# Three-layer feature interaction on one core: product operand held in PSUM, third layer's sums in the bank of the pair sums, and two batch tiles per GpSimd addition

**Profiler page.** One profiled execution on the slowest core, in us unless ns is written; L12 is line 12 of the kernel. 1 busy time (PEld: TensorE's weight loads), 2 busy tenths in 40 slices (PEclk: granted clock), 3 DMA queues, 4 the chain that ended last, 5 costly groups with the idle time before them and its releaser, 6 DMA issues.

```text
span 1194.9 us, 20407 instructions
## 1 busy us (share of the span) xinstructions
PE 1165.6 (98%) x5328; PEld 952.2 (80%) x5328; DVE 1029.4 (86%) x2965; ACT 905.6 (76%) x2958; POOL 983.3 (82%) x912
## 2 busy tenths in 40 slices
PE   4999999999999999999999999999999999999996
PEld 2888888788887888788887888888888788887885
DVE  5999996999879998899979999799996999969972
ACT  4888885788768886788857888588885788857882
POOL 4989996899868997789978899689896899968983
PEclk9999999999999999999999999999999999999998
DMA  8322221122221122221122221122220222202001
GB/s 299 154 86 86 86 84 38 51 86 85 86 83 27 63 86 85 83 85 33 57 86 84 84 85 44 46 85 85 84 85 3 86 86 86 84 12 76 7 1 53
DMA packets 32837, 89.73 MB, mean 75 GB/s; under 512 B 22096, under 2 KB 26448, under 8 KB 28496
## 3 DMA queue, kind: packets, MB, share of 16 engines
q1 hardware_dynamic: 32000, 87.45, 20.3%
q10 hardware_dynamic: 720, 0.98, 0.3%
HBM read 86.84 MB, written 1.57 MB: 74 GB/s over the span
## 4 chain that ended last, share of the span: by engine, by line
PE 93%; DVE 4%; issue 1%; DMA 1%; POOL 1%; ACT 0%; POOLq 0%; ACTq 0%; DVEq 0%
PE y L253 23%; PE y L255 23%; PE y L254 23%; PE r_ps L301 6%; PE pair_ps L290 6%; PE x_ps L253 4%; PE x_ps L255 4%; PE x_ps L254 4%; DVE acc_d L467 2%; DVE z L423 1%; PE x_ps L266 1%; DMA w_b<-w0b 1%; POOL acc_a L541 1%; DVE z_l L436 1%; DVE out L447 0%
## 5 line engine op out<-in xcount | busy, mean ns | idle before, releaser
L541 POOL TENSOR_TENSOR acc_a<-acc_a,prod 128x512 f32<-128x512 f32 x512 | 694.7, 1357 | 131.1 <-ACT prod L361 82.6
L361 ACT ACTIVATE prod<-y,xn 128x128 f32<-128x128 f32 x2048 | 584.7, 374 | 171.8 <-PE y L255 142.7
L467 DVE SCALAR_TENSOR_TENSOR acc_d<-y,xn,acc_d 128x128 f32<-128x128 f32 x2176 | 616.4, 341 | 69.9 <-PE y L255 66.5
L253 PE MATMUL y<-w_h,x_h 128*128 128x512 f32 (+1 forms) x1280 | 534.3, 417 | 2.7 <-DVE x_l L442 1.7
L255 PE MATMUL y<-w_h,x_l 128*128 128x512 f32 (+1 forms) x1280 | 498.2, 389 | 0.0
L254 PE MATMUL y<-w_l,x_h 128*128 128x512 f32 (+1 forms) x1280 | 497.5, 389 | 0.0
L253 PEld LDWEIGHTS y<-w_h,x_h 128*128 128x128 f32 x1280 | 241.3, 189 | 67.7 <-DVE acc_d L467 11.2
L254 PEld LDWEIGHTS y<-w_l,x_h 128*128 128x128 f32 x1280 | 241.9, 189 | 54.8
L255 PEld LDWEIGHTS y<-w_h,x_l 128*128 128x128 f32 x1280 | 240.9, 188 | 50.5
L361 ACT ACTIVATE acc_a<-y,xn 128x128 f32<-128x128 f32 x512 | 146.6, 370 | 34.3 <-PE y L255 28.9
L423 DVE TENSOR_TENSOR z<-xa 128x512 f32<-128x512 f32 x189 | 171.2, 906 | 0.2
(11 more groups left out here) (34 smaller groups left out, 518.8 us busy)
## 6 DMA issues: line engine op xcount, KB each, us to landing
xa<-x_all SPq DMA_DIRECT2D x31, 2304.0 KB, 8.6
diag<-x_row SPq DMA_DIRECT2D x256, 10.0 KB, 2.0
xn<-x_row SPq DMA_DIRECT2D x32, 80.0 KB, 8.0
w_s<-w SPq DMA_DIRECT2D x1, 2496.0 KB, 14.4
pair<-w SPq DMA_DIRECT2D x9, 256.0 KB, 15.4
out<-out SPq DMA_DIRECT2D x3, 512.0 KB, 2.6
xa<-x_all SPq DMA_DIRECT2D x1, 1024.0 KB, 10.5
xa<-x_all SPq DMA_DIRECT2D x1, 768.0 KB, 7.7
```

What stands on the lines that cost most here:

```text
L253: pe.matmul(out_, w_h, m_h, start=start, stop=False)
L361: last = act.activation(dst[:, s, :], y[bank][:, s, :], ACT.Copy, scale=xn[g % 2][:, t, CJ * c + s:CJ * c + s + 1])
L467: step = dve.scalar_tensor_tensor(out=acc, in0=y[bank][:, s, :], scalar=x, in1=acc if f else b1_row[:, :], op0=ALU.mult, op1=ALU.add)
L541: return pool.tensor_tensor(out_, in0, in1, ALU.add)
```

**Old kernel.**

- time, median of 3 runs: 1195.35 us (1194.69 to 1196.35)
- span of the profiled execution: 1194.9 us
- busy: TensorE, VectorE, GpSimd, ScalarE: 1165.6, 1029.4, 983.3, 905.6 us
- TensorE's share of the chain that ended last: 93%
- TensorE weight load of y waiting for VectorE's acc_d: 11.2 us in 24 waits
- VectorE product z<-xa, 128x512, 189 of them: mean 906 ns
- ScalarE copy z_h<-z, 128x512: mean 604 ns
- ScalarE copy pair<-pair_ps, 128x320: mean 451 ns (700 to 800 us)

**Computes.**

```python
def _cin_layer(X0, Xi, W, b):
    H = W.shape[0]
    F0_, Fi = (X0.shape[1], Xi.shape[1])
    Wr = W.reshape(H, F0_, Fi)
    return jnp.einsum('hjk,bjd,bkd->bhd', Wr, X0, Xi) + b[None, :, None]
X0 = embedded_features              # (1024, 39, 16)
Xi, res = X0, []
for W, b in Ws:                     # three layers, 128 outputs each
    Xi = _cin_layer(X0, Xi, W, b)
    res.append(Xi.sum(axis=2))
return jnp.concatenate(res, axis=1) # (1024, 384)
```

**Modification.** Three things are changed. ScalarE copies slot 0 of the field rows of a step (the plain rows) into a PSUM bank x_ps once per step, and VectorE's products read it there; the bank comes free because the pair sums and r share one bank, and a new wait keeps the two apart. acc_a, acc_d, prod and x2 hold two tiles side by side, and GpSimd adds both tiles in one instruction (the last two tiles are added one by one); what waited for one tile now waits for the pair. TensorE makes both pair sums of two tiles within the odd tile behind them, at chunks 1 and 5, and ScalarE saves them at chunks 2 and 6. The first layer's raw weights now lie in out1 and out2.

```diff
@@ -66,9 +66,10 @@
 SUM_AT = [r + 6 for r in FORM_AT]
 X1_AT = SUM_AT[-1] + 2
 OUT0_AT = X1_AT + 7
-PAIR_AT, SAVE_AT = 4, 6
+PLAIN_AT = FORM_AT[-1] + 6
+PAIR_AT, SAVE_AT = (1, 5), (2, 6)
 R_FROM, R_CHUNKS = CHUNKS + 8, 6
 F32 = mybir.dt.float32
@@ -108,11 +109,13 @@
         y = [psum(f"y{b}", [P, CJ, HID]) for b in range(BANKS)]
         z = psum("z", [P, STEP])
         x1_ps = psum("x1_ps", [P, STEP])
-        pair_ps = psum("pair_ps", [P, TILE_B, JX])
-        r_ps = psum("r_ps", [P, GROUP_B])
-        w0_a = sb("w0_a", [P, ZT, HID])
-        w0_b = sb("w0_b", [P, ZT, HID])
+        third = psum("third", [P, STEP])
+        pair_ps = third[:, 0:TILE_B * JX].rearrange("k (b j) -> k b j", j=JX)
+        r_ps = third[:, TILE_B * JX:TILE_B * JX + GROUP_B]
+        x_ps = psum("x_ps", [P, STEP])
         w0_h = sb("w0_h", [P, ZT, HID], F32R)
         w0_l = sb("w0_l", [P, ZT, HID], F32R)
         w1_h = sb("w1_h", [P, FIELDS, HID], F32R)
@@ -132,15 +135,19 @@
         z_h = [sb(f"z_h{p}", [P, STEP], F32R) for p in range(2)]
         z_l = [sb(f"z_l{p}", [P, STEP], F32R) for p in range(2)]
-        acc_d = [sb(f"acc_d{p}", [P, 2, HID]) for p in range(2)]
-        acc_a = [sb(f"acc_a{p}", [P, CJ, HID]) for p in range(2)]
-        prod = [sb(f"prod{p}", [P, CJ, HID]) for p in range(NA - 1)]
-        x2 = [sb(f"x2_{p}", [P, HID]) for p in range(2)]
+        acc_d = [sb(f"acc_d{p}", [P, 2, 2, HID]) for p in range(2)]
+        acc_a = [sb(f"acc_a{p}", [P, 2, CJ, HID]) for p in range(2)]
+        prod = [sb(f"prod{p}", [P, 2, CJ, HID]) for p in range(NA - 1)]
+        x2 = [sb(f"x2_{p}", [P, 2, HID]) for p in range(2)]
         pair = sb("pair", [P, JX, GROUP_B])
         w1_f = pair[:, 0:FIELDS, :]
         out0 = sb("out0", [P, BATCH])
         out1 = sb("out1", [P, BATCH])
         out2 = sb("out2", [P, BATCH])
+        w0_a = out1[:, 0:ZT * HID].rearrange("p (g m) -> p g m", m=HID)
+        w0_b = out2[:, 0:ZT * HID].rearrange("p (g m) -> p g m", m=HID)
...
@@ -287,7 +295,10 @@
                 pe.wait_ge(s_x2, tile + 1)
                 if tile > 0:
                     pe.wait_ge(s_pair_sb, tile)
-                pe.matmul(pair_ps[:, :, :], x2[tile % 2][:, :], diag[par][:, t, :, :],
+                if tile > 0 and tile % GROUP_TILES == 0:
+                    pe.wait_ge(s_out2, tile // GROUP_TILES)
+                pe.matmul(pair_ps[:, :, :], x2[tile // 2 % 2][:, tile % 2, :], diag[par][:, t, :, :],
                           start=True, stop=True).then_inc(s_pair, 1)
             def layer2(i, js):
@@ -317,8 +328,8 @@
                     r = t * CHUNKS + c
                     if r in SUM_AT and g + 1 < NSTEPS:
                         sum_products(g + 1, SUM_AT.index(r))
-                    if c == PAIR_AT and tile >= 2:
-                        pair_sums(tile - 2)
+                    if c in PAIR_AT and tile % 2 and tile > 1:
+                        pair_sums(tile - 3 + PAIR_AT.index(c))
                     n = tile % GROUP_TILES * CHUNKS + c - R_FROM
                     if tile >= GROUP_TILES and 0 <= n < R_CHUNKS:
                         layer2(tile // GROUP_TILES - 1,
@@ -340,6 +351,12 @@
                 rows = slice(0, P if t < FULL else LAST_ROWS)
                 act.activation(z_h[par][rows, :], z[rows, :], ACT.Copy).then_inc(s_zh, 1)
+            def plain_x(g):
+                act.wait_ge(s_x[g % 2], 16 * (g // 2 + g % 2))
+                act.wait_ge(s_z, ZT * g)
+                act.activation(x_ps[:, :], xa[g % 2][:, 0, :], ACT.Copy).then_inc(s_xp, 1)
             def round_x1(g):
                 act.wait_ge(s_sum0, ZT * g + ZT)
                 act.activation(x1_h[g % 2][:, :], x1_ps[:, :], ACT.Identity, bias=b0_s[:, 0:1]).then_inc(s_x1h, 1)
@@ -349,16 +366,16 @@
                 bank = bank_of(tile, c)
                 k = ACT_CHUNKS.index(c)
                 if k == 0:
+                    if tile >= 4:
+                        act.wait_ge(s_x2, tile // 2 * 2 - 2)
+                    dst = acc_a[tile // 2 % 2]
+                else:
                     if tile >= 2:
-                        act.wait_ge(s_x2, tile - 1)
-                    dst = acc_a[tile % 2]
-                else:
-                    if tile >= 1:
-                        act.wait_ge(s_chain, CHAIN * (tile - 1) + k)
+                        act.wait_ge(s_chain, CHAIN * (tile // 2 - 1) + k)
                     dst = prod[k - 1]
                 act.wait_ge(s_y[bank], filled(tile, c))
                 for s in range(CJ):
-                    last = act.activation(dst[:, s, :], y[bank][:, s, :], ACT.Copy,
+                    last = act.activation(dst[:, tile % 2, s, :], y[bank][:, s, :], ACT.Copy,
                                           scale=xn[g % 2][:, t, CJ * c + s:CJ * c + s + 1])
                 last.then_inc(s_act, 1)
@@ -400,17 +417,21 @@
                     act.wait_ge(s_xn[g % 2], 16 * (g // 2 + 1))
                 for c in ACT_CHUNKS:
                     r = t * CHUNKS + c
+                    if g == 0 and r == 0:
+                        plain_x(1)
+                    if g + 2 < NSTEPS and r == PLAIN_AT:
+                        plain_x(g + 2)
                     if g + 1 < NSTEPS:
                         for k in range(ZT):
                             if r == own_chunk(ACT_CHUNKS, ROUND_AT[k]):
                                 round_z(g + 1, k)
                         if r == own_chunk(ACT_CHUNKS, X1_AT):
                             round_x1(g + 1)
-                    if c == SAVE_AT and tile >= 2:
-                        if tile == 2:
+                    if c in SAVE_AT and tile % 2 and tile > 1:
+                        if tile == 3:
                             act.wait_ge(s_w1l, CHUNKS)
-                        save_pair(tile - 2)
+                        save_pair(tile - 3 + SAVE_AT.index(c))
                     weigh(tile, c)
             save_pair(NTILES - 2)
             save_pair(NTILES - 1)
@@ -420,7 +441,7 @@
             def form_z(g, t, z=z[:, :]):
                 x = xa[g % 2]
                 if t < FULL:
-                    step = dve.tensor_tensor(z, x[:, 1 + t, :], x[:, 0, :], ALU.mult)
+                    step = dve.tensor_tensor(z, x_ps[:, :] if g else x[:, 0, :], x[:, 1 + t, :], ALU.mult)
                 else:
                     step = dve.tensor_tensor(z[0:LAST_ROWS, :], x[0:LAST_ROWS, 1 + FULL, :],
                                              x[0:LAST_ROWS, 2 + FULL, :], ALU.mult)
@@ -454,9 +475,9 @@
                 for s in range(fields_of(c).stop - fields_of(c).start):
                     x = xn[g % 2][:, t, CJ * c + s:CJ * c + s + 1]
                     f = CJ * DVE_CHUNKS.index(c) + s
-                    acc = acc_d[tile % 2][:, f % 2, :]
-                    if f == 0 and tile >= 2:
-                        dve.wait_ge(s_x2, tile - 1)
+                    acc = acc_d[tile // 2 % 2][:, tile % 2, f % 2, :]
+                    if f == 0 and tile >= 4:
+                        dve.wait_ge(s_x2, tile // 2 * 2 - 2)
                     if s == 0:
                         dve.wait_ge(s_y[bank], filled(tile, c))
                     if f > 1:
@@ -515,6 +536,7 @@
                             if r == own_chunk(DVE_CHUNKS, FORM_AT[k]):
                                 if k == 0:
                                     dve.wait_ge(s_x[(g + 1) % 2], 16 * ((g + 1) // 2 + (g + 1) % 2))
+                                    dve.wait_ge(s_xp, g + 1)
                                 dve.wait_ge(s_zl, ZT * (g + 1) + k)
                                 form_z(g + 1, k)
                         if r == own_chunk(DVE_CHUNKS, X1_AT + 1):
@@ -546,20 +568,26 @@
                 pool.wait_ge(s_w1h, q + 1)
                 pool.tensor_tensor(w1_l[:, fields_of(q), :], w1_f[:, fields_of(q), :],
                                    w1_h[:, fields_of(q), :].bitcast(F32), ALU.subtract).then_inc(s_w1l, 1)
-            for tile in range(NTILES):
-                par = tile % 2
-                whole, half = acc_a[par][:, :, :], acc_a[par][:, 0:2, :]
-                chained = CHAIN * tile
+            def sum_tiles(p, both, tiles, chained):
+                last = 2 * p + both.stop - 1
+                a, d = acc_a[p % 2][:, both, :, :], acc_d[p % 2][:, both, :, :]
                 for k in range(NA - 1):
-                    pool.wait_ge(s_act, act_through(tile, ACT_CHUNKS[k + 1]))
-                    add(whole, whole, prod[k][:, :, :], chained + k).then_inc(s_chain, 1)
-                add(half, half, acc_a[par][:, 2:4, :], chained + NA - 1).then_inc(s_chain, 1)
-                pool.wait_ge(s_dve, dve_through(tile, DVE_CHUNKS[-1]))
-                add(half, half, acc_d[par][:, :, :], chained + NA).then_inc(s_chain, 1)
-                if tile >= 2:
-                    pool.wait_ge(s_pair, tile - 1)
-                add(x2[par][:, :], acc_a[par][:, 0, :], acc_a[par][:, 1, :],
-                    chained + CHAIN).then_inc(s_x2, 1)
```

(13 more changed lines are left out.)

**Forecast.** The prediction took TensorE to bound the kernel and summed 1195 + 50 (stalls for x2) - 7 (VectorE's relief) + 4 (tail) = 1242 us, shaded to 1238, range 1203 to 1256.

**Effect.** The kernel now needs 3.4% more time.

The changed kernel takes 1236.70 us (median of 4 runs, 1235.84 to 1237.20), against 1195.78 us of the kernel before in the same runs: ratio 1.0342, 95% interval 1.0329 to 1.0354, 41 us slower.

What follows compares the result with a forecast made beforehand.

Steps and rivals of the forecast that it cites:

- TensorE bounds the kernel and the change removes none of its work: TensorE, busy 98% of the span, loses no matmul; only about 11 us of its waiting on VectorE can be gained.
- A 1024-element addition takes 2.4 us, the chain 13.6: GpSimd: a wide addition takes 2.4 us, 2.5 with hand-over; a pair's whole chain takes 13.6 us.
- The chain of the last pair starts 5.0 us into the fourth tile: Fourth tile of a step: chunk 2's end at 3.96 us, plus copy 0.60 and save 0.45, starts GpSimd's additions at 5.0.
- x2 is wanted after 17.0 us, so 1.6 us of stall: TensorE wants the last pair's x2 at 17.0 us, has it at 18.6: 1.6 us stall in 31 steps, 50 us.
- VectorE's relief gives back 7 us: Steady part: of TensorE's 11 us of waiting on VectorE, some 7 us come back.
- The tail costs 4 us, behind the last tile: Behind the last tile, the shared chain and two single ones end about 4 us later.
- The sum: Whole kernel: 1195 + 50 - 7 + 4 = 1242 us, shaded to 1238.
- the shading by 4 us: Whole kernel: the summed 1242 us was lowered to 1238, since GpSimd may run faster with fewer collisions.
- The way to the other side: ScalarE absorbs copy and save, wide additions take under 2.2 us, x2 arrives in time: 1190 us; faster given 0.13.

Runs made afterwards that it cites:

- both parts undone: The changed kernel with GpSimd adding tile by tile and VectorE's products reading both operands from SBUF, without plain rows in PSUM: 1224.45 us, ratio 1.0256.

**Why the prediction was right, and where steps of it missed.**

The main cause of the measured 41 us: the shared chain of GpSimd additions for two tiles begins only when the second tile's chunk 2 is weighed, takes 13.8 us, and so delivers the x2 of a step's last two tiles 1.28 us after TensorE wants it, in 30 steps; in the last step TensorE waits 2.36 us. With the pair sums asked for two chunks (1.4 us) later, and the third layer's matmuls moved back to suit, the kernel took 1199.96 us instead of 1236.70; with GpSimd adding tile by tile again and all else kept it took 1190.81.

- **TensorE bounds the kernel and the change removes none of its work.** Right. 1165.6 us busy before and 1169.7 after. Half as many GpSimd additions and shorter VectorE products could give back only what TensorE had waited for.
- **A 1024-element addition takes 2.4 us, the chain 13.6.** Right: 2.41 us in the trace, 2.55 with the hand-over, and the whole chain takes 13.8 us. (The forecast's terms, 4 x 2.5 + 2 x 1.4 + 0.7, make 13.5 and not 13.6.) The extrapolation from 256 and 512 elements, about 2.2 ns an element, held. The Trainium skill, GPSIMD Engine Reference, section 3.1, gives about 2.6 cycles an element at 1.2 GHz for an addition with two tensor inputs; by estimate from these two figures that is 2.17 ns. The trace agrees ((2.41 - 1.30) us over 512 elements is 2.17 ns).
- **The chain of the last pair starts 5.0 us into the fourth tile.** A miss: it started after 4.45. The forecast took the end of chunk 2's weighing in the kernel before, 3.96 us, and added the 0.60 us copy of the plain rows and the 0.45 us save of the pair sums, which stand ahead of chunk 2 in ScalarE's queue. In the changed kernel that weighing ends after 4.37 us, so the two moved it by 0.4 us and not 1.05. The copy holds 0.1 us of that: ScalarE had waited 0.32 us for TensorE at this place, and with the copy moved behind chunk 2 the kernel took 1236.40 us, with steps shorter by 0.1 us and not 0.6. With the pair sum and its save placed behind chunk 2 the chain started after 4.11 us, so these two hold the rest, about 0.34. They were moved together, and either could account for it. In the changed kernel ScalarE begins to weigh chunk 2 after 3.16 us. TensorE now makes a pair sum (0.54 us) before chunk 1, which the forecast left out at this end though it counted it at the other; with it the last matmul of chunk 2 starts after 2.63 us, and as ScalarE begins 0.50 us behind such a start where it waits for TensorE, that makes 3.13 by estimate. The save starts after 2.84 us and occupies ScalarE for 0.32, which makes 3.16. How much each does alone was not tried.
- **x2 is wanted after 17.0 us, so 1.6 us of stall.** The 17.0 is right to the second digit (16.99). With the start at 4.45 the stall is 1.28, and a plain step got longer by 1.41 us; 31 of them make 44 us and not 50.
- **VectorE's relief gives back 7 us.** Nearly right: in the kernel before two successive steps were longer by 1.08 and 0.31 us, with TensorE waiting for VectorE, in six places of the run, and these 8.3 us are gone.
- **The tail costs 4 us, behind the last tile.** Near in size, wrong in place. The last step and the tail cost 6.8, or 5.4 without the one ordinary stall that is counted above, and only 0.6 of it lies behind the last y. The rest is in the last step: without product sums its tiles are shorter, the wait for x2 grows to 2.36 us, and a second one of 1.35 follows it.
- **The sum.** Forecast 1195 + 50 - 7 + 4 = 1242, shaded to 1238. Measured, from the traces: 31 x 1.41 = 43.7, less 8.3, less 0.3 from the start and from small differences between steps, plus 5.4, gives 40.5 (the spans of the two profiles differ by 40.4, the medians of the times by 40.9). The stall was 6 us too large in the forecast and the tail 1.4 too small, and the shading by 4 us, argued from fewer collisions, stands for none of these terms: that 1238 lies so close to 1236.7 owes something to luck; the mechanism doesn't.
- **The way to the other side.** It had asked for two things at once: ScalarE absorbing the copy and the save, and additions under 2.2 us. The first came true in large part (0.4 us of the 1.05 was left) and wasn't enough; the additions took 2.41 us.

What the forecast did not see: the PSUM operand is no mere relief but what keeps the wide additions bearable. With the plain rows left in SBUF and the wide additions kept, the kernel took 1306.45 us, 70 more than with them in PSUM, and the products 1316 ns instead of 687. With tile-by-tile additions the same operand was worth 34 us (1224.45 against 1190.81). The kernel before loses little to this, though 184 of its 189 products also begin while an addition runs: that addition has only 0.26 us to go in the median, and the products' median is 815 ns, where one that meets no addition takes about 690. So the two parts of the change are not independent, and the 8 to 11 us of waits that the kernel before shows say nothing of what the operand is worth beside wide additions.

**What to carry to other kernels.**

Joining two units of work into one instruction saves fixed costs on that engine, but nothing starts before the second unit is there, and the whole wide chain lies between it and the next user; reckon both ends of that interval from the moment the last unit becomes ready, on the engine that bounds the kernel, and place the consumer behind it (two chunks later, with the neighbouring work moved back to suit, took back 37 of 41 us here). Durations of work put ahead of that moment in another engine's queue are not simply added: 1.05 us of it moved the moment by 0.4 us here. An engine that is 82% busy and not bounding gains nothing from being 69% busy. Where VectorE multiplies two SBUF operands beside GpSimd, an operand in PSUM can be worth far more than the kernel before shows; here it was worth 34 us beside additions of 512 elements and 70 us beside additions of 1024.

**What the runs showed of the hardware.**

A VectorE product of two SBUF operands (128x512, float32) and a GpSimd addition of SBUF tensors exclude each other for whole instructions. A product of 0.68 us that met a 2.4 us addition took 2.79 us and ended 0.55 us after it, and an addition of 1.30 us that met the product took 1.60. Every product that began with more than 0.2 us of an addition still to run, and more than about 65 ns behind its start, ended 0.55 to 0.56 us after that addition: 115 products in the kernel before, 172 in the one with both parts undone, 63 in the one with wide additions and both operands in SBUF. Where the addition began 65 ns ahead or less, in 27 places of the last, it was the addition that took longer, about 3.0 us instead of 2.40. With one operand in PSUM the 186 products took 0.678 to 0.700 us, all of them, though 119 began while an addition ran. The Trainium skill says this in SBUF — State Buffer, section "Who interferes with whom": a VectorE instruction with two SBUF inputs contends with a GpSimd instruction that reads SBUF, the later one blocks until the first is done, and with at most one SBUF input, outside the 2-port performance modes, it doesn't. The traces agree in both halves.

The loss that this makes took two values in one and the same run: in the kernel with both parts undone, products took 759 ns in the median (60 to 160 us) with steps of 33.75 us, and 1075 ns (700 to 800 us) with steps of 35.2 us, the slip lying at the first third-layer stretch.
